# Six row buffers in the heads' output product, and an earlier start and split in the two layers' small products

## The chip, the cores and the metric

The kernel runs on all 8 cores of one Trainium2 chip. Each core computes one of the 8 rows of the batch, with the same program and without any exchange between cores. The metric is the device time of one execution in microseconds (us), that of the slowest core. A profiled execution lists each core's span, from its first to its last instruction; the trace read here is that of the slowest one, core 6.

## What is computed

The reference is a decoder of two layers with a norm behind each half. Layer 0 is a gated scan and a product with ternary weights, layer 1 an attention with relative positions, and then, as its second half, a stack of two local attention layers, each with a feed-forward part. Only two places matter here. The first is the end of the attention with relative positions:

```python
ctx = jnp.transpose(ctx, (0, 2, 1, 3)).reshape(b, s, d)
return ctx @ W_out + b_out                  # then x = _layernorm(x + that)
```

The second is the start of each of the two local layers (N = 2048 rows per core, 8 heads of 64):

```python
h = shift_token(x)                          # the second 512 columns come from the row before
qkv = h @ wqkv
q, k, v = jnp.split(qkv, 3, axis=-1)
q = l2norm(q) * qs                          # each head's row divided by its length
k = l2norm(k) * ksc
q, k = rotary_xpos(q, k)                    # q * cos * scale + rotate_half(q) * sin * scale; k with / scale
```

## The kernel before

The program is a chain of stages. Each stage writes one instruction stream per engine by hand; engines are ordered by semaphores alone, and a stage ends when all five engines have come to its end. Inside an engine the instructions run in the order in which the code issues them, and so do the DMAs of one queue: SP has its own queue, POOL (GpSimd) another. PE is TensorE, DVE VectorE, ACT ScalarE.

**The heads' output product, `stage_rel_out`.** It goes over 16 tiles t of 128 rows. PE projects a tile (`project`, 16 products and 2 for the bias), DVE adds it to x and takes the row moments (`summed`), ACT makes the norm's factors and writes the normed row twice: in bf16 into `xh` (its semaphore is `xh_ok`) and in place into `xt[t]` (`norm`). The next stage wants the rows transposed, with their second 512 columns moved down by one row. So SP transposes the first 512 columns of `xh` by DMA into `xb` (`turn_lo`, semaphore `lo_in`); POOL moves the second 512 columns by three DMAs into `xs`, one row lower (`move`, `xs_in`), and writes the tile out for later (`spill`); and SP transposes `xs` into `u` (`turn_hi`, `hi_in`). SP issues lo of tile i, then hi of tile i-2. There are four `xh` and three `xs`: ACT's `norm(t)` waits until `turn_lo(t-4)` and the moves of tiles t-4 and t-3 have landed, and POOL's `move(t)` waits until `turn_hi(t-3)` has landed. POOL issues the loads of the next layer's weights (`load_qk`, 8 DMAs) before the first move.

**The small products, `stage_qkv_rotary`.** It runs twice, once for each layer L (`l0_`, `l1_`). There are 32 steps n, 16 of k and then 16 of q, each a 128 x 512 tile. In step n PE multiplies (8 products into `pm`), ACT copies the result to bf16 (`raw`) and squares it (`sq`); one step later PE rotates the copy by a product with `rotm` (`rotate`) and sums the squares per head (`norm_sum`, into 8 rows of PSUM). POOL multiplies the copy by the cosine table `T1` (`straight`) and DVE the rotated tile by the sine table `T2` (`turn`); POOL adds the two into `hb` (`both`). Four steps make a group m, and the lengths of a group take this way: DVE clips the sums (`clip`), ACT inverts them (`invert`), DVE splits the inverse into a high and a low bf16 part in `ihl` (`split`, semaphore `hilo`), PE spreads them over 128 rows into the single PSUM tile `sps` (`spread_inv`, `spread`), and DVE multiplies step n-8's tile by them (`scale`, `done`). `spread_inv` of a step waits for `scale` of the step before, since `sps` is one buffer. DVE's step n is `scale(n-8)` and `turn(n-1)`; where n is a multiple of 4, `split((n-8)//4)` stands ahead of them and `clip` behind.

The tables of k and of q are four DMAs of 512 KB on SP's queue: cosk, sink, cosq, sinq. DVE waits for the q table's last half, multiplies all four by the per-row factors `qsc` (two instructions for each of k and q), then gives POOL its signal (`tab`), clears the ones' columns of `V` and the two `ihl`, and only then comes to `turn(0)`.

After the 32 steps PE multiplies the 16 tiles of v; the last 8 `spread_inv` stand between the first of these.

Of the kernel before, what the change touches and what calls it, by code (L numbers as in the profile page):

```python
# [8 lines left out]
BF16 = mybir.dt.bfloat16  # L9
# [1244 lines left out]
def stage_rel_out(c):  # L1254

    nc, dram = c.nc, c.dram
    xt, hb, pm = c.xt, c.hb, c.pm
    x_back = c.sem("r_xback")
# [8 lines left out]
    xs_in = [c.sem(f"r_oxs{k}") for k in range(3)]  # L1267
    lo_in = [c.sem(f"r_olo{k}") for k in range(4)]
    hi_in = [c.sem(f"r_ohi{k}") for k in range(3)]
    with ExitStack() as es:  # L1270
# [9 lines left out]
        xh = [loc(f"xh{k}", (128, D), BF16) for k in range(4)]  # L1280
        xs = [loc(f"xs{k}", (128, 512), BF16) for k in range(3)]
        pA = [pm[:, 0:1024], pm[:, 1024:2048]]

        def moves(t):

            return 48 * (t // 3 + 1) - (16 if t % 3 == 0 else 0)

        with nc.Block() as block:

            @block.sync  # L1290
            def _(q):
                def turn_lo(t):
                    q.wait_ge(xh_ok, t + 1)
                    q.dma_start_transpose(out=wide(c.XB[:, 0:4 * T])[:, :, 128 * t:128 * (t + 1)], in_=xh[t % 4][:, 0:512]).then_inc(lo_in[t % 4], 16)

                def turn_hi(t):
                    q.wait_ge(xs_in[t % 3], moves(t))
                    q.dma_start_transpose(out=wide(c.U[:, 4 * T:8 * T])[:, :, 128 * t:128 * (t + 1)], in_=xs[t % 3][:]).then_inc(hi_in[t % 3], 16)
# [10 lines left out]
                for k in range(4):  # L1309
                    q.wait_ge(lo_in[k], 16 * (NTT // 4))  # L1310
                for k in range(3):
                    q.wait_ge(hi_in[k], 16 * ((NTT - k + 2) // 3))
# [1173 lines left out]
```

## Time and profile before

| what | value |
|---|---|
| three runs | 3302.26, 3476.82 and 3552.93 us, median 3476.82 |
| profiled execution | 3277.8 us, span of its slowest core 3276.2 us (cores 3257.2 to 3276.2) |
| PE busy over the span | 2793.5 us, 85% |
| heads' output product, from PE's first product to the next stage's first DMA | 1477.07 to 1564.62 |
| small products of layer 0, PE | 1568.31 to 1710.02 (its last product starts at 1708.99 in a row of four, 1.03 us) |
| small products of layer 1, PE's first | 2428.87 |

The three runs lie 0.7%, 6.1% and 8.4% above the profiled execution. Everything below is read from the profiled one, on its own clock: 0 is the first instruction of core 6. A start and a length in the timeline are those of one instruction, or of several like it in a row where the line ends in x and a number above 1.

### The profile page before, as it was taken

How to read it: one execution, taken by the hardware profiler on the slowest of the kernel's cores; microseconds unless marked ns; L12 is line 12 of the kernel's file. 1: busy time of each engine (PE TensorE's matmuls, PEld its weight loads, DVE VectorE, ACT ScalarE, POOL GpSimd, SP SyncE). 2: the span in 40 equal slices, each digit the busy share in tenths (PEclk: the TensorE clock that was granted, in tenths of full speed). 3: DMA queues.
4: the chain of work that ended last, by engine and by line, in shares of the span. 5: the costliest groups of instructions: out<-in, count | busy, mean ns of one | idle time of the engine just before them, and what ended most of it. 6: DMA issues, size and time to landing. Idle time of an engine off the chain costs nothing. (4 is left out here: it accounts for less than half of the span.)

```text
span 3276.2 us, 46128 instructions; the slowest of 8 cores (3257.2 to 3276.2 us)
## 1 busy us (share of the span) xinstructions
PE 2793.5 (85%) x14219; PEld 1255.5 (38%) x14219; DVE 1551.2 (47%) x2683; ACT 1520.8 (46%) x2023; POOL 620.5 (19%) x717
## 2 busy tenths in 40 slices
PE   6982969978888888947788879999978797899999
PEld 3431423334444444423233334444432343344443
DVE  4887853444555555546446751111136477211114
ACT  2873764247777777736336641110024476211104
POOL 3000220001111011104540122212037011532200
PEclk9996989979999999878895669999989756899999
DMA  5233372145666666549206662223030266433322
GB/s 152 49 55 119 65 169 101 53 121 160 170 167 165 169 163 175 145 100 245 56 15 101 121 121 40 39 39 52 1 65 1 51 124 122 80 83 75 57 38 103
DMA packets 446757, 321.50 MB, mean 98 GB/s; under 512 B 291377, under 2 KB 406858, under 8 KB 443674
## 3 DMA queue, kind: packets, MB, share of 16 engines
q1 hardware_dynamic: 393488, 210.37, 25.5%
q0 software_dynamic: 50272, 107.83, 17.8%
q8 instruction: 126, 2.06, 0.3%
q14 instruction: 109, 0.89, 0.1%
q10 hardware_dynamic: 2762, 0.34, 0.1%
HBM read 229.49 MB, written 86.57 MB: 96 GB/s over the span
## 5 line engine op out<-in xcount | busy, mean ns | idle before, releaser
L1143 ACT ACTIVATE xb<-pm 128x1024 bf16<-128x1024 f32 x512 | 504.9, 1022 | 99.3 <-PE pm L1003 60.7
L2002 ACT ACTIVATE l_Pb<-u,R 128x640 bf16<-128x640 f32 (+4 forms) x256 | 186.6, 755 | 133.1 <-DVE R L1926 86.3
L1926 DVE CUSTOM_DVE_ANT_0 u<-pm,l_cn 128x640 f32<-128x640 f32 (+4 forms) x256 | 186.7, 738 | 91.7 <-PE pm L1857 62.6
L1003 PE MATMUL pm<-R 65*128 65x512 bf16 (+3 forms) x640 | 188.8, 355 | 30.8 <-ACT Pn L1138 23.8
L2151 PE MATMUL pm<-xb,l_w1b 128*128 128x512 bf16 x648 | 168.0, 382 | 24.3 <-PEq L1809 24.3
L1001 PE MATMUL pm<-R 65*128 65x512 bf16 (+3 forms) x576 | 176.5, 368 | 10.8 <-ACT Pn L1138 7.5
L2158 PE MATMUL pb<-xb,l_w1b 128*128 128x512 bf16 x672 | 173.5, 381 | 0.0
L2158 PE MATMUL pb<-u,l_w1b 128*128 128x512 bf16 x672 | 172.5, 379 | 0.0
L2151 PE MATMUL pm<-u,l_w1b 128*128 128x512 bf16 x648 | 168.1, 382 | 0.0
L1857 PE MATMUL pm<-hb 64*128 64x512 bf16 (+3 forms) x448 | 151.3, 422 | 19.2 <-DVE R L1926 16.9
L2214 DVE SCALAR_TENSOR_TENSOR hb<-pb,l_b1c,hb 128x2048 bf16<-128x2048 f32 x16 | 37.6, 2351 | 183.4 <-PE pb L2158 183.4
L1877 PE MATMUL pb<-R,u 128*128 128x65 bf16 x1104 | 102.7, 235 | 24.8 <-DMA u<-l_Pb 24.7
L2200 ACT ACTIVATE hb<-pm,l_b1c 128x512 bf16<-128x512 f32 x64 | 38.7, 688 | 182.3 <-PE pm L2151 182.3
L1889 PE MATMUL pb<-R,xb 128*128 128x512 bf16 x256 | 110.6, 581 | 14.2 <-DMA xb<-u 5.2
L1028 PE MATMUL pb<-xb,VE 128*65 128x512 bf16 x384 | 119.0, 399 | 0.0
L1877 PEld LDWEIGHTS pb<-R,u 128*128 128x128 bf16 x1104 | 77.4, 124 | 108.4 <-issue 107.4
L1151 DVE COPY qst<-pb 128x512 f32<-128x512 f32 x128 | 87.7, 685 | 63.2 <-DMA sc_qre<-qst 50.1
L1026 PE MATMUL pb<-xb,VE 128*66 128x512 bf16 x384 | 112.4, 382 | 0.0
L1159 DVE TENSOR_TENSOR pm<-pm,X 128x960 f32<-128x960 f32 (+1 forms) x64 | 76.8, 1199 | 68.1 <-PE pm L984 67.8
L690 PE MATMUL pm<-xb,R 128*128 128x512 bf16 x384 | 96.6, 389 | 14.4 <-DMA selq<-c_selq 14.4
L1138 ACT ACTIVATE Pn<-pm 128x960 bf16<-128x960 f32 (+1 forms) x64 | 63.8, 997 | 85.4 <-DVE pm L1159 81.5
L2151 PEld LDWEIGHTS pm<-xb,l_w1b 128*128 128x128 bf16 x648 | 63.5, 98 | 101.8 <-issue 26.3
(358 smaller groups left out, 5469.0 us busy)
## 6 DMA issues: line engine op xcount, KB each, us to landing
sc_qre<-qst SPq DMA_DIRECT2D x128, 256.0 KB, 3.1
X<-sc_qre SPq DMA_DIRECT2D x64, 512.0 KB, 4.7
l_w1b<-l1f_w POOLq DMA_DIRECT2D x42, 512.0 KB, 5.2
X<-x SPq DMA_DIRECT2D x32, 512.0 KB, 17.2
sc_e<-Pn SPq DMA_DIRECT2D x64, 256.0 KB, 2.9
X<-sc_zi POOLq DMA_DIRECT2D x32, 512.0 KB, 6.3
Pr<-sc_e SPq DMA_DIRECT2D x64, 128.0 KB, 3.3
sc_y<-X POOLq DMA_DIRECT2D x16, 512.0 KB, 4.7
```

The lines of the kernel that those rows point to most:

```text
L1001: m = q.matmul(o[:, 0:left], KR[h % 2][:, 128 * kt:128 * (kt + 1)], Qs[h % 2][:, q0:q0 + left], start=True, stop=True)
L1003: m = q.matmul(o[:, left:512], KL[h % 2][:, 128 * kt:128 * (kt + 1)], Qs[h % 2][:, q0 + left:q0 + 512], start=True, stop=True)
L1026: q.matmul(o, v66, a_tile(g, kt, 0, 512), start=first, stop=False)
L1028: q.matmul(o[0:65, :], v65, a_tile(g, kt, 0, 512), start=False, stop=False)
L1143: q.activation(out=a_tile(g, 2 * u, 0, 1024), in_=SB[n % 2], func=AF.Exp).then_inc(p_exp)
L1857: t = q.matmul(S[n % 2][:, lo:hi], lq, kk[r0:r0 + 64, 128 * ks[0] + lo:128 * ks[0] + hi], start=True, stop=True)
L1877: t = q.matmul(op[half % 2][:, 65 * (h % 4):65 * (h % 4) + 65], PT[n % NPT][:, 128 * i:128 * (i + 1)], V[kt][:, 65 * h:65 * h + 65], start ...
L1889: m = q.matmul(wp, XB[:, T * (4 + d) + 128 * t:T * (4 + d) + 128 * (t + 1)], wo[d][:, o:o + 512], start=(d == 0), stop=(d == 3))
L1926: q.tensor_tensor_reduce(out=sb[n % NSB][:, 0:w], in0=S[n % 2][:, 0:w], in1=cn[:, 640 - w:640], scale=1.0, scalar=1e30, op0=OP.add, op1=OP ...
L2002: q.activation(out=Pb[n % NPB][:, 0:w], in_=sb[n % NSB][:, 0:w], func=AF.Exp, scale=-1.0, bias=mn[:, n % 4:n % 4 + 1]).then_inc(p_exp)
L2151: t = q.matmul(pm[0:M, blk(nb)], w[:, d * M:(d + 1) * M], hsh[d][:, blk(nb)], start=(d == 0), stop=(d == 7))
L2158: t = q.matmul(pb[0:M, blk(nb)], w[:, (8 + d) * M:(9 + d) * M], hsh[d][:, blk(nb)], start=(d == 0), stop=(d == 7))
```

## The change

In `stage_rel_out` there are six `xh` and six `xs` (`NX = 6`); `xs` now lies in the upper half of `xb`, and hi follows lo at a distance of three tiles. In `stage_qkv_rotary` the k tables have their own semaphore, are scaled first, and POOL starts on them; the q tables are scaled, and the ones of `V` written, in DVE's step 10; POOL waits for the q tables in its step 16; and `split(m)` stands in DVE's step 4m+7, no longer in step 4m+8.

```diff
+    NX = 6
-        xh = [loc(f"xh{k}", (128, D), BF16) for k in range(4)]
-        xs = [loc(f"xs{k}", (128, 512), BF16) for k in range(3)]
+        xh = [loc(f"xh{k}", (128, D), BF16) for k in range(NX)]
+        xs = [c.XB[:, 4 * T + 512 * k:4 * T + 512 * (k + 1)] for k in range(NX)]
...
-                for i in range(NTT + 2):
+                for i in range(NTT + 3):
                     if i < NTT:
                         turn_lo(i)
-                    if i >= 2:
-                        turn_hi(i - 2)
+                    if i >= 3:
+                        turn_hi(i - 3)
...
                 def move(t):
                     q.wait_ge(xh_ok, t + 1)
-                    if t >= 3:
-                        q.wait_ge(hi_in[t % 3], 16 * (t // 3))
+                    if t >= NX:
+                        q.wait_ge(hi_in[t % NX], 16 * (t // NX))
...
                 def norm(t):
-                    if t >= 4:
-                        q.wait_ge(lo_in[t % 4], 16 * (t // 4))
-                        q.wait_ge(xs_in[(t - 4) % 3], moves(t - 4))
-                        q.wait_ge(xs_in[(t - 3) % 3], moves(t - 3))
+                    if t >= NX:
+                        q.wait_ge(lo_in[t % NX], 16 * (t // NX))
+                        q.wait_ge(xs_in[(t - NX) % NX], moves(t - NX))
+                        q.wait_ge(xs_in[(t - NX + 1) % NX], moves(t - NX + 1))
...
+    tab_in = [c.sem(P + f"tabin{k}") for k in range(2)]
                 for k, (a, b) in enumerate((("c_cosk", "c_sink"), ("c_cosq", "c_sinq"))):
-                    q.dma_start(out=T1[k], in_=dram[a]).then_inc(ld, 16)
-                    q.dma_start(out=T2[k], in_=dram[b]).then_inc(ld, 16)
+                    q.dma_start(out=T1[k], in_=dram[a]).then_inc(tab_in[k], 16)
+                    q.dma_start(out=T2[k], in_=dram[b]).then_inc(tab_in[k], 16)
...
                 for n in range(34):
                     if n >= 2:
                         both(n - 2)
+                    if n == 16:
+                        q.wait_ge(tab, 2)
                     if n < 32:
                         straight(n)
...
-                q.wait_ge(ld, 80)
-                for k, f in ((0, 1.0), (1, -8.0)):
+                def table(k, f):
+                    q.wait_ge(tab_in[k], 32)
                     q.tensor_scalar(out=T1[k], in0=T1[k], scalar1=qsc[:, 2 * k:2 * k + 1], scalar2=f, op0=OP.mult, op1=OP.mult)
-                    t = q.tensor_scalar(out=T2[k], in0=T2[k], scalar1=qsc[:, 2 * k + 1:2 * k + 2], scalar2=f, op0=OP.mult, op1=OP.mult)
-                t.then_inc(tab)
-                for tt in range(NTT):
-                    q.memset(V[tt].rearrange("p (h e) -> p h e", e=65)[:, :, 64:65], 1.0)
+                    q.tensor_scalar(out=T2[k], in0=T2[k], scalar1=qsc[:, 2 * k + 1:2 * k + 2], scalar2=f, op0=OP.mult, op1=OP.mult).then_inc(tab)
                 for k in range(2):
                     q.memset(ihl[k][:], 0.0)
+                q.wait_ge(ld, 16)
+                table(0, 1.0)
                 q.drain()
                 for n in range(1, 40):
-                    if n >= 8 and n % 4 == 0:
-                        split((n - 8) // 4)
+                    if 7 <= n < 39 and n % 4 == 3:
+                        split((n - 7) // 4)
                     if n >= 8:
                         scale(n - 8)
                     if n < 33:
                         turn(n - 1)
                         if n % 4 == 0:
                             clip(n // 4 - 1)
+                    if n == 10:
+                        table(1, -8.0)
+                        for tt in range(NTT):
+                            q.memset(V[tt].rearrange("p (h e) -> p h e", e=65)[:, :, 64:65], 1.0)
+                        q.drain()
```

Where the order of instructions moves, it reads so. SP's queue in the heads' output product, the first transposes, before (`xb<-ro_xh` is lo, `u<-ro_xs` is hi, the last digit is the buffer):

```order
L1294 DMA_TRANSPOSE xb<-ro_xh0 128x4x128
L1294 DMA_TRANSPOSE xb<-ro_xh1 128x4x128
L1294 DMA_TRANSPOSE xb<-ro_xh2 128x4x128
L1298 DMA_TRANSPOSE u<-ro_xs0 128x4x128
L1294 DMA_TRANSPOSE xb<-ro_xh3 128x4x128
L1298 DMA_TRANSPOSE u<-ro_xs1 128x4x128
```

and after (the `xs` lie in `xb` now, so hi reads `u<-xb`):

```order
L1295 DMA_TRANSPOSE xb<-ro_xh0 128x4x128
L1295 DMA_TRANSPOSE xb<-ro_xh1 128x4x128
L1295 DMA_TRANSPOSE xb<-ro_xh2 128x4x128
L1295 DMA_TRANSPOSE xb<-ro_xh3 128x4x128
L1299 DMA_TRANSPOSE u<-xb 128x4x128
L1295 DMA_TRANSPOSE xb<-ro_xh4 128x4x128
```

One more lo stands ahead of the first hi, and from there on every lo is one place earlier against the hi's.

DVE at the start of the small products of layer 0, before (`xb<-xb,l0_qsc` is the scaling of one table, `l0_t2` is `turn`):

```order
L1697 TENSOR_SCALAR xb<-xb,l0_qsc 128x2048
L1698 TENSOR_SCALAR xb<-xb,l0_qsc 128x2048
L1697 TENSOR_SCALAR xb<-xb,l0_qsc 128x2048
L1698 TENSOR_SCALAR xb<-xb,l0_qsc 128x2048
L1701 MEMSET R0 128x8 x15
L1701 MEMSET l0_V 128x8
L1703 MEMSET l0_ihl0 40x512
L1703 MEMSET l0_ihl1 40x512
L1688 TENSOR_TENSOR l0_t2_0<-pb,xb 128x512
```

and after:

```order
L1705 MEMSET l0_ihl0 40x512
L1705 MEMSET l0_ihl1 40x512
L1701 TENSOR_SCALAR xb<-xb,l0_qsc 128x2048
L1702 TENSOR_SCALAR xb<-xb,l0_qsc 128x2048
L1691 TENSOR_TENSOR l0_t2_0<-pb,xb 128x512
```

Two scalings and 16 of the memsets have left the place ahead of `turn(0)`, and two memsets stand ahead of the wait.

DVE from its step 10 to its step 12 in layer 0, before (`hb<-hb,pb` is `scale`, CAST and the TENSOR_TENSOR into `l0_ihl` are `split`, `l0_nr<-pb` is `clip`):

```order
L1693 TENSOR_TENSOR hb<-hb,pb 128x512
L1688 TENSOR_TENSOR l0_t2_1<-pb,xb 128x512
L1693 TENSOR_TENSOR hb<-hb,pb 128x512
L1688 TENSOR_TENSOR l0_t2_0<-pb,xb 128x512
L1679 CAST l0_ihl1<-l0_nr 8x512
L1681 TENSOR_TENSOR l0_ihl1<-l0_nr,l0_ihl1 8x512
L1693 TENSOR_TENSOR hb<-hb,pb 128x512
L1688 TENSOR_TENSOR l0_t2_1<-pb,xb 128x512
L1673 TENSOR_SCALAR l0_nr<-pb 8x512
```

and after:

```order
L1696 TENSOR_TENSOR hb<-hb,pb 128x512
L1691 TENSOR_TENSOR l0_t2_1<-pb,xb 128x512
L1701 TENSOR_SCALAR xb<-xb,l0_qsc 128x2048
L1702 TENSOR_SCALAR xb<-xb,l0_qsc 128x2048
L1721 MEMSET R0 128x8 x15
L1721 MEMSET l0_V 128x8
L1682 CAST l0_ihl1<-l0_nr 8x512
L1684 TENSOR_TENSOR l0_ihl1<-l0_nr,l0_ihl1 8x512
L1696 TENSOR_TENSOR hb<-hb,pb 128x512
L1691 TENSOR_TENSOR l0_t2_0<-pb,xb 128x512
L1696 TENSOR_TENSOR hb<-hb,pb 128x512
L1691 TENSOR_TENSOR l0_t2_1<-pb,xb 128x512
```

The split has moved ahead of one `scale` and one `turn`, and in this one group the q tables and the memsets stand directly ahead of it.

## Rows read from the trace of the kernel before

**Rows 1.** Stretches of the heads' output: busy by engine, granted clock, DMA share, GB/s

```profile
1490.00:1505.00 15.00, 15.00 (x71) 6.80 (x70) 10.94 (x20) 11.76 (x20) 5.90 (x11) 1.00 1.09 255
...
1535.00:1550.00 15.00, 7.04 (x33) 2.99 (x31) 7.99 (x15) 10.35 (x20) 8.47 (x16) 0.91 1.12 242
1550.00:1565.00 15.00, 0.00 (x0) 0.00 (x0) 0.00 (x0) 2.24 (x2) 4.24 (x8) 0.50 0.78 172
```

**Rows 2.** Waits in 1477:1565: in total, times, longest

```profile
POOL ro_xs L1321 <- DMA u<-ro_xs: 29.6, 8, 12.4
...
ACT ro_xh L1402 <- DMA ro_xs<-ro_xh: 9.6, 5, 3.3
```

**Rows 3.** Timeline, end of the heads' output: DVE's, ACT's, POOL's, SP's last rows

```profile
1545.10 0.15 DVE L350 TENSOR_SCALAR ro_sc<-ro_mv 128x1 f32<-128x1 f32 x1
...
1549.87 1.24 ACT L1402 ACTIVATE ro_xh<-X,ro_sc 128x1024 bf16<-128x1024 f32 x1 [2.30 <-DMA ro_xs<-ro_xh]
...
1553.19 7.08 SPq L1298 DMA_TRANSPOSE u<-ro_xs  x3
1564.62 0.34 SPq L1549 DMA_DIRECT2D l_qsc<-l1f_qk  x1
...
1555.35 0.55 POOL L1321 DMA_DIRECT2D ro_xs<-ro_xh  x1 [0.16 <-issue]
```

**Rows 4.** DMA issues in 1564:1590, layer 0's tables: KB, us to landing

```profile
xb<-c_sink SPq DMA_DIRECT2D x1, 512.0 KB, 10.0
...
xb<-c_sinq SPq DMA_DIRECT2D x1, 512.0 KB, 11.8
```

**Rows 5.** Timeline, layer 0's start: sink's issue, DVE, `straight`, PE's third rotation

```profile
1565.95 0.43 SPq L1553 DMA_DIRECT2D xb<-c_sink  x1
...
1578.83 0.75 DVE L1697 TENSOR_SCALAR xb<-xb,l_qsc 128x2048 bf16<-128x2048 bf16 x1 [33.58 <-DMA xb<-c_sinq]
...
1581.55 0.56 DVE L1701 MEMSET R<- 128x8 bf16 x15
...
1581.79 2.26 POOL L1572 TENSOR_TENSOR l_t<-l_w1b,xb 128x512 f32<-128x512 bf16 x2 [16.17 <-DVE xb L1698]
...
1584.19 0.59 PE L1592 MATMUL pb<-l_w1b,l_rotm 128*128 128x512 bf16 x1 [5.46 <-DVE l_t L1688]
```

**Rows 6.** Timeline, layer 0's first split: POOL's `both(3)`, DVE, PE

```profile
1591.74 1.27 POOL L1577 TENSOR_TENSOR hb<-l_t 128x512 bf16<-128x512 f32 x1
...
1593.66 0.69 DVE L1688 TENSOR_TENSOR l_t<-pb,xb 128x512 f32<-128x512 f32 x1 [1.66 <-PE pb L1592]
...
1598.92 0.37 PE L1606 MATMUL pb<-l_ihl,sel8h 40*128 40x512 bf16 x1 [0.93 <-DVE l_ihl L1681]
```

**Rows 7.** Waits in 1568:1712, PE for the splits (columns as in Rows 2)

```profile
PE pb L1606 <- DVE l_ihl L1681: 11.4, 8, 2.0
```

**Rows 8.** Timeline, two of PE's spreads, ACT's second inverse, DVE's scale

```profile
1604.47 0.39 PE L1606 MATMUL pb<-l_ihl,sel8h 40*128 40x512 bf16 x1
...
1607.25 0.39 PE L1606 MATMUL pb<-l_ihl,sel8h 40*128 40x512 bf16 x1
...
1602.19 0.72 ACT L1648 ACTIVATE l_nr<-l_nr,cmisc 8x512 f32<-8x512 f32 x1
...
1607.82 0.69 DVE L1693 TENSOR_TENSOR hb<-hb,pb 128x512 bf16<-128x512 bf16 x1 [1.50 <-PE pb L1606]
```

**Rows 9.** The split's two lines, both layers: ns least/median/most

```profile
L1679 DVE CAST l_ihl<-l_nr x16: 404/800/1323, 1596.6 to 2548.5; 8x512 bf16<-8x512 f32 x16
...
L1681 DVE TENSOR_TENSOR l_ihl<-l_nr,l_ihl x16: 680/1594/1602, 1597.2 to 2549.0; 8x512 bf16<-8x512 f32 x16
```

**Rows 10.** A stretch of layer 0's small products (columns as in Rows 1)

```profile
1625.00:1630.00 5.00, 4.88 (x13) 1.50 (x13) 1.88 (x3) 1.59 (x3) 2.14 (x2) 0.66 0.01 3
```

**Rows 11.** Timeline, layer 1's start: PE's third rotation

```profile
2445.19 0.59 PE L1592 MATMUL pb<-l_w1b,l_rotm 128*128 128x512 bf16 x1 [5.15 <-DVE l_t L1688]
```

More of the change, by code:

```diff
@@ L1266, in stage_rel_out @@
     y_done = c.sem("r_oy")
-    xs_in = [c.sem(f"r_oxs{k}") for k in range(3)]
-    lo_in = [c.sem(f"r_olo{k}") for k in range(4)]
-    hi_in = [c.sem(f"r_ohi{k}") for k in range(3)]
+    xs_in = [c.sem(f"r_oxs{k}") for k in range(NX)]
+    lo_in = [c.sem(f"r_olo{k}") for k in range(NX)]
+    hi_in = [c.sem(f"r_ohi{k}") for k in range(NX)]
     with ExitStack() as es:
@@ L1293, in turn_lo @@
                     q.wait_ge(xh_ok, t + 1)
-                    q.dma_start_transpose(out=wide(c.XB[:, 0:4 * T])[:, :, 128 * t:128 * (t + 1)], in_=xh[t % 4][:, 0:512]).then_inc(lo_in[t % 4], 16)
+                    q.dma_start_transpose(out=wide(c.XB[:, 0:4 * T])[:, :, 128 * t:128 * (t + 1)], in_=xh[t % NX][:, 0:512]).then_inc(lo_in[t % NX], 16)
                 def turn_hi(t):
-                    q.wait_ge(xs_in[t % 3], moves(t))
-                    q.dma_start_transpose(out=wide(c.U[:, 4 * T:8 * T])[:, :, 128 * t:128 * (t + 1)], in_=xs[t % 3][:]).then_inc(hi_in[t % 3], 16)
+                    q.wait_ge(xs_in[t % NX], moves(t))
+                    q.dma_start_transpose(out=wide(c.U[:, 4 * T:8 * T])[:, :, 128 * t:128 * (t + 1)], in_=xs[t % NX][:]).then_inc(hi_in[t % NX], 16)
                 q.dma_start(out=bB[:], in_=bass.AP(dram["b_out"].tensor, 0, [[0, 96], [1, D]])).then_inc(ld, 16)
@@ L1303, in _ @@
                     q.dma_start(out=c.xr[4 + j], in_=bass.AP(dram["sc_xspill"].tensor, j * 128 * T, [[T, 128], [1, T]])).then_inc(x_back, 16)
-                for i in range(NTT + 2):
+                for i in range(NTT + 3):
                     if i < NTT:
                         turn_lo(i)
-                    if i >= 2:
-                        turn_hi(i - 2)
[L1309 to L1312, printed above, removed]
+                    if i >= 3:
+                        turn_hi(i - 3)
+                for k in range(NX):
+                    q.wait_ge(lo_in[k], 16 * ((NTT - k + NX - 1) // NX))
+                    q.wait_ge(hi_in[k], 16 * ((NTT - k + NX - 1) // NX))
             @block.gpsimd
@@ L1318, in move @@
                     q.wait_ge(xh_ok, t + 1)
-                    if t >= 3:
-                        q.wait_ge(hi_in[t % 3], 16 * (t // 3))
-                    q.dma_start(out=xs[t % 3][1:113, :], in_=xh[t % 4][0:112, 512:1024]).then_inc(xs_in[t % 3], 16)
-                    q.dma_start(out=xs[t % 3][113:128, :], in_=xh[t % 4][112:127, 512:1024]).then_inc(xs_in[t % 3], 16)
+                    if t >= NX:
+                        q.wait_ge(hi_in[t % NX], 16 * (t // NX))
+                    q.dma_start(out=xs[t % NX][1:113, :], in_=xh[t % NX][0:112, 512:1024]).then_inc(xs_in[t % NX], 16)
+                    q.dma_start(out=xs[t % NX][113:128, :], in_=xh[t % NX][112:127, 512:1024]).then_inc(xs_in[t % NX], 16)
                     if t:
-                        q.dma_start(out=xs[t % 3][0:1, :], in_=xh[(t - 1) % 4][127:128, 512:1024]).then_inc(xs_in[t % 3], 16)
+                        q.dma_start(out=xs[t % NX][0:1, :], in_=xh[(t - 1) % NX][127:128, 512:1024]).then_inc(xs_in[t % NX], 16)
                 def spill(t):
@@ L1397, in norm @@
                     row_rates(q, c, mv[t % 2], sc[t % 2])
-                    if t >= 4:
-                        q.wait_ge(lo_in[t % 4], 16 * (t // 4))
-                        q.wait_ge(xs_in[(t - 4) % 3], moves(t - 4))
-                        q.wait_ge(xs_in[(t - 3) % 3], moves(t - 3))
-                    q.activation(out=xh[t % 4][:], in_=xt[t], func=AF.Identity, scale=sc[t % 2][:, 0:1], bias=sc[t % 2][:, 1:2]).then_inc(xh_ok)
+                    if t >= NX:
+                        q.wait_ge(lo_in[t % NX], 16 * (t // NX))
+                        q.wait_ge(xs_in[(t - NX) % NX], moves(t - NX))
+                        q.wait_ge(xs_in[(t - NX + 1) % NX], moves(t - NX + 1))
+                    q.activation(out=xh[t % NX][:], in_=xt[t], func=AF.Identity, scale=sc[t % 2][:, 0:1], bias=sc[t % 2][:, 1:2]).then_inc(xh_ok)
                     q.activation(out=xt[t], in_=xt[t], func=AF.Identity, scale=sc[t % 2][:, 0:1], bias=sc[t % 2][:, 1:2]).then_inc(y_done)
```

2 lines of the change are left out of this document (1 added, 1 removed).

## The prediction

> **What bounds the kernel now.** The page has PE busy for 85% of the span, and its chain of waits reaches back only into the last feed-forward part, so it says nothing of the two places that change. I went to each place by its own stretch: first the stretches (who is busy), then the waits (who is late), then the timeline (by how much).
>
> In the heads' output product PE is through by 1542 (7.04 us busy from 1535 on, then none) [rows 1] and is nobody's bound. POOL waits 29.6 us in total for a hi transpose to free an `xs`, and ACT 9.6 us for moves to free an `xh` [rows 2]. At the end DVE is done with the last tile at 1545.25, ACT writes its `xh` only at 1549.87, POOL moves it at 1555.35, the last three hi's are issued until 1560.27, and the next stage begins at 1564.62 [rows 3]. Against the buffers as the cause stands the DMA share: 1.09 and 1.12 in the steady stretches, at about 250 GB/s; the 16 DMA engines always have something in flight, and only the last stretch, at 0.78, leaves some free [rows 1].
>
> In the small products PE is the bound with holes in it. It loses 5.46 us at the start of layer 0, waiting for `turn(0)`, which waits for the tables [rows 5], and 5.15 us at the same place of layer 1 [rows 11]. Then it waits for the split in front of each of the 8 groups, 11.4 us in total, 2.0 at most [rows 7]; layer 1 repeats this pattern. Between, one step takes 2.78 us, from spread to spread (1604.47 to 1607.25) [rows 8].
>
> **The change part by part.**
>
> *Six buffers.* At best every wait behind the last tile goes: ACT begins 4.62 sooner (1545.25 for 1549.87), and POOL moves the tile when it is written (1551.11) and not at 1555.35, 4.24 sooner: 8.9 together. At worst lo of a later tile now stands ahead of each hi, and the last hi comes one such transpose later, 7.08/3 = 2.4 [rows 3]; a move has the same spills ahead of it as before, so I see no further loss. The same bytes pass the same DMA engines, and the nearest row for what can be gained is what these had free: 15 x (1 - 0.78) = 3.3 us in the last stretch [rows 1], part of which is the barrier behind the last landing. I take 2 us, between -2.4 and 8.9. The Trainium skill, Trainium Kernel Development and Optimization, section Key Constraints, has DMAs of the SP, ACT and POOL queues share the same 16 engines, so that issuing from several saves issue time only. By that rule this term is 0, and the sum 2 less; the share above 1 agrees with it.
>
> *k tables first, start of each layer.* The last k table lands at 1565.95 + 10.0 = 1576.0 [rows 4, 5]; DVE now begins there and not at 1578.83, 2.8 sooner. It gives POOL the signal after two scalings instead of four, two of up to 0.75 us fewer, 1.3 by the timeline's overlap. POOL's first `straight` so moves 4.1 sooner, from 1581.79 to 1577.7. With the memsets gone too, `turn(0)` ends at about 1577.7 + 0.7 = 1578.4; PE comes to its waiting rotation at 1584.19 - 5.46 = 1578.7 [rows 5], and the wait is gone. What is late next is POOL. In front of the first split it was not yet: `both(3)` ended at 1593.01, and `turn(5)` began at 1593.66, for PE [rows 6]. With all of POOL 4.1 sooner, `turn(5)` follows `both(3)` at 1588.9 and ends at 1589.6, the split comes directly behind (0.80 + 1.59 [rows 9]) and is done at 1592.0, and the first spread starts near 1592.4 instead of 1598.92 [rows 6]: 6.5 sooner, with the first split wait in it. `turn(6)`, now behind the split, costs PE 0.5 at its rotation. I take 6.0 per layer; the ends are 4.1, POOL's shift alone, and 6.5.
>
> *Split a step sooner.* The other seven waits of a layer are 11.4 - 0.9 = 10.5 [rows 6, 7]. In its new place the split meets a DVE that is free for 1.50 us per step [rows 8]. It takes 2.4 at the median, so `scale` behind it starts 0.9 late. It may be late: it starts 0.57 behind the spread, lasts 0.69, and the next spread needs it 2.78 behind the first [rows 8], so 1.52 late costs PE nothing. With the longest CAST and subtraction, 1.32 + 1.60 = 2.92 [rows 9], it is 1.42 late, still inside. I take all 10.5; the low end is 7, if each keeps 0.5.
>
> *q tables and memsets in step 10.* They had lain under the wait at the start; now two scalings of 0.75 and 0.6 of memsets [rows 5] stand ahead of the second split. With it that is 1.5 + 0.6 + 2.4 = 4.5 us, less the 1.50 free and the 1.52 allowed: PE waits 1.5 once per layer for `scale(3)`. But POOL works beside it there. The split's subtraction takes 0.68 in its fastest case and 1.59 at the median [rows 9], 2.3 times as long; so lengthened, the scalings take 3.4 and the wait is 3.4. I take 2.7, nearer to that end, since POOL hardly pauses in that stretch. The Trainium skill, GPSIMD Engine Reference, section Specifications, says that GpSimd shares its SBUF interfaces with VectorE, and that they contend when a DVE instruction runs in a two-port mode or has two SBUF inputs. This speaks against moving the scalings under POOL's work; the spread of the subtraction agrees, no row shows a scaling beside POOL, and uncontended the sum would be 1.2 us per layer better. POOL's wait for the q tables in step 16 costs nothing: they are scaled five steps earlier.
>
> *Clock.* Behind two of the split waits the granted clock is 0.66 for 5 us [rows 10], some at the lower level of 1.2 GHz; that loses 5 x 0.34 = 1.7 each, 3.4 per layer. If the waits go, so may these. One new wait remains, so I take 1.7, between 0 and 3.4.
>
> *Sum.* A layer: 6.0 + 10.5 - 2.7 + 1.7 = 15.5. Two layers and the buffers: 31 + 2 = 33. The profiled execution took 3277.8, so **3244.8**, 1.0% less. The low ends give -2.4 + 2 x (4.1 + 7 - 3.4) = 13, that is 3265; the high ends 8.9 + 2 x (6.5 + 10.5 - 1.5 + 3.4) = 47, that is 3231. The median of the three runs lies 6.1% above the profiled execution; from it the same gain leads to 3444, from the lowest run to 3269.
>
> **The rivals.**
>
> *The buffers did hold the heads' output.* Then the term is 8.9 and the time 3238. For it speak POOL's 29.6 us of waiting; against it a DMA share above 1 all through.
>
> *The split only changes its wait.* DVE gains 1.50 + 1.52 = 3.02 us of room, and the split at its longest needs 2.92: 0.1 us to spare. If DVE is later than that, `spread_inv` waits for `scale` instead of for the split, and the seven waits stay under another name. A layer then keeps 6.0 - 2.7 = 3.3, and the time is 3277.8 - 2 - 6.6 = 3269. This is the change not doing what it says.
>
> *Slower: DVE stands behind the split.* The split now comes two steps behind its `clip` instead of three, and waits for ACT's inverse; behind it in DVE's queue are `scale` and `turn`, for which PE waits. In the rows the second inverse is done at 1602.91 and DVE would be free for it at 1607.82 - 1.50 = 1606.32 [rows 8]: 3.4 to spare. If the inverse came late by x, PE would lose x - 0.6 in each of 14 groups (3.02 of room less 2.4). The change turns into a loss when 14 (x - 0.6) outweighs 33 less the clock's 3.4, from x = 2.7; at two steps, x = 5.6, it costs 70 and the time is 3318. Against it: ACT waits itself for the clip, which doesn't move, and comes 3.4 us too early.
>
> **How the numbers follow.** The forecast, with its own range of 3231 to 3265, has 0.50; the buffers 0.08, the changed wait 0.12, the slower case 0.03. That is 0.73 for the program as its profiled execution shows it. The other 0.27 is for the figure on record being, like the one before, the median of runs that scatter from 3302 to 3553: then it lies near 3444, and 1% about it reaches 3480. The range goes from 3225, 0.2% under the likeliest one's low end, to 3480 and leaves out a tenth or less. A measurement of this kernel can tell about 2%, 66 us, from no change; no case gains that much, and the slower one loses 1.2%. So within 2% has 0.87; 0.09 for faster and 0.04 for slower are what scattered runs can make of it, faster being likelier as the gain is real in most cases.
>
> **What the profile after would show.** PE's wait of 5 us at the third rotation gone in both layers, POOL's first `straight` 4 us nearer to the stage's first DMA. No wait of PE for the split behind the first group, and one wait of 1.5 to 3.4 us at the fifth spread. The small products' PE time, 1568.3 to 1710.0, some 15.5 shorter. In the heads' output ACT and POOL without waits for buffers, but the stage as long as before to 2 us, at a DMA share still above 1. Wrong would be: spreads that wait for `scale` in every group (3269), heads' output shorter by 6 or more (3238), DVE idle for ACT's inverse (slower), or a scaling in step 10 that takes no more than 0.75 (a little faster).

## The result, and the profile after

| | before | after |
|---|---|---|
| median of 8 runs each | 3336.18 us (3274.44 to 3552.93) | 3264.64 us (3234.51 to 3442.11) |
| profiled execution | 3277.8 us | 3251.89 us |
| span of the slowest core, and the mean of the 8 cores | 3276.2, 3267.5 | 3250.3, 3231.7 |

The ratio of the times is **0.9868, 95% interval 0.9825 to 0.9912**: 1.3% faster, and no change lies outside the interval. Against the 3277.8 us of the profiled execution before, the ratio means 3234.5 us (3220.4 to 3249.0). The medians and ranges hold disturbed executions that the ratio leaves out; two profiles below are such ones too: e7's, on all cores, which is why it decides nothing, and e8's, on the cores 4 to 7, where the cores 0 to 3 alone give the same stages within 0.3 us (93.5, 128.2 and 128.9 us).

Where it came from is read by stages, since the slowest core is a different one in each run. A stage is taken from its first transfer on SyncE to that of the next (layer: to the next stage's first weights on GpSimd), core by core, and averaged over the 8 cores. The heads' output product went from 96.3 to 94.2 us, layer 0's small products and what surrounds them from 148.0 to 132.1, layer 1's from 148.2 to 132.5: 2.1 + 15.9 + 15.8 = 33.8 us (36.0 in a second profile of the same kernel, e12 below). The 714 us between the layers stayed within 1.2.

**Heads' output.** Stretches of the kernel after on core 4, columns as in [rows 1]:

```profile
1498.56:1513.56 15.00, 15.00 (x71) 6.78 (x70) 10.93 (x20) 11.94 (x21) 6.36 (x12) 1.00 1.12 277
...
1528.56:1543.56 15.00, 11.38 (x53) 4.98 (x51) 11.32 (x20) 12.52 (x20) 7.16 (x14) 1.00 1.25 237
1543.56:1558.56 15.00, 0.00 (x0) 0.00 (x0) 0.00 (x0) 2.87 (x4) 5.53 (x11) 0.53 1.01 242
```

The waits of that stretch, beside [rows 2]:

```profile
POOL xb L1321 <- DMA u<-xb: 22.1, 5, 9.8
...
DVE X L1380 <- PE pm L1350: 13.5, 16, 1.9
...
ACT ro_xh L1402 <- DMA xb<-ro_xh: 0.3, 1, 0.3
```

SP's own waits for POOL's moves in 1477:1565, before (core 6) and after (core 4):

```profile
SPq L1297 <- DMA ro_xs<-ro_xh: 14.4, 7, 6.3
...
SPq L1298 <- DMA xb<-ro_xh: 1.4, 1, 1.4
```

And the timeline's last rows, beside [rows 3]:

```profile
1543.01 0.15 DVE L350 TENSOR_SCALAR ro_sc<-ro_mv 128x1 f32<-128x1 f32 x1
...
1544.42 1.24 ACT L1402 ACTIVATE ro_xh<-X,ro_sc 128x1024 bf16<-128x1024 f32 x1 [0.24 <-issue]
...
1554.50 2.75 SPq L1295 DMA_TRANSPOSE xb<-ro_xh  x1
1557.34 5.16 SPq L1299 DMA_TRANSPOSE u<-xb  x4
1564.79 0.34 SPq L1550 DMA_DIRECT2D l_qsc<-l1f_qk  x1
```

ACT's wait for buffers is gone (9.6 to 0.3), POOL's is not (29.6 to 22.1). ACT's last `xh` follows DVE's last instruction by 1.41 us where it was 4.77. But from that `xh` to the next stage it is now 1564.79 - 1544.42 = 20.4 us, where it was 1564.62 - 1549.87 = 14.8 [rows 3], with the DMA share above 1 until 1558. Core 4 is the longest here: the mean of the 8 cores is 17.9 after and 15.0 before (15.8 in e12), so a part of what ACT gained was lost behind it. SP's queue shows where: it hardly waits for moves any more (14.4 to 1.4 us), and still it issues the last `lo` only at 1554.50, 8.8 us behind the end of ACT's `xh`, since its transposes go out one after the other, 1.2 to 4.0 us each from 1506 on.

**Layer 0.** The timeline's rows on core 4 beside [rows 5, 6], and the fifth spread with what DVE does ahead of it:

```profile
1577.93 0.75 DVE L1701 TENSOR_SCALAR xb<-xb,l_qsc 128x2048 bf16<-128x2048 bf16 x1 [11.96 <-DMA xb<-c_sink]
1579.57 2.26 POOL L1573 TENSOR_TENSOR l_t<-l_w1b,xb 128x512 f32<-128x512 bf16 x2 [13.78 <-DVE xb L1702]
1580.35 0.38 PE L1595 MATMUL pb<-l_w1b,l_rotm 128*128 128x512 bf16 x1 [1.22 <-DVE l_t L1691]
...
1594.06 0.39 PE L1609 MATMUL pb<-l_ihl,sel8h 40*128 40x512 bf16 x1
...
1601.84 1.14 DVE L1701 TENSOR_SCALAR xb<-xb,l_qsc 128x2048 bf16<-128x2048 bf16 x1
1602.90 1.75 DVE L1702 TENSOR_SCALAR xb<-xb,l_qsc 128x2048 bf16<-128x2048 bf16 x1
1604.63 0.57 DVE L1721 MEMSET R<- 128x8 bf16 x15
...
1605.38 0.56 DVE L1682 CAST l_ihl<-l_nr 8x512 bf16<-8x512 f32 x1
1606.02 1.60 DVE L1684 TENSOR_TENSOR l_ihl<-l_nr,l_ihl 8x512 bf16<-8x512 f32 x1
1607.65 0.69 DVE L1696 TENSOR_TENSOR hb<-hb,pb 128x512 bf16<-128x512 bf16 x1
...
1608.48 0.37 PE L1609 MATMUL pb<-l_ihl,sel8h 40*128 40x512 bf16 x1 [3.08 <-DVE hb L1696]
```

The third rotation waits 1.22 us and not 5.46. The eight waits for the split are gone from the list of waits; one wait of 3.08 for `scale(3)` is there in their place, behind the scalings of step 10. In layer 1 the same spread waits 2.26:

```profile
2461.06 0.37 PE L1609 MATMUL pb<-l_ihl,sel8h 40*128 40x512 bf16 x1 [2.26 <-DVE hb L1696]
```

Behind layer 0's wait the granted clock falls, the one time within the 24 spreads that follow the first (core 4, columns as in [rows 1]):

```profile
1609.06:1614.06 5.00, 5.00 (x14) 1.50 (x14) 2.45 (x5) 2.25 (x4) 3.73 (x4) 0.66 0.00 0
1614.06:1619.06 5.00, 5.00 (x21) 1.75 (x19) 3.43 (x6) 1.60 (x4) 4.58 (x4) 1.00 0.01 2
```

It is the same 0.66 as in [rows 10], a part of it at the lower level of 1.2 GHz: 14 products in 5 us where 21 fit. In e12 the same wait in layer 1 (3.09 us, core 4) has no such fall behind it.

### The profile page after: what moved, and what is told of

The parts are those of the page before. It is cut to its first block and busy times, and to the rows that moved or that the text cites. A ratio compares the mean times of both kernels' runs of the same rounds, so it can differ in the third digit from the quotient of the medians.

```text
span 3250.3 us, 46132 instructions; the slowest of 8 cores (3200.3 to 3250.3 us)
## 1 busy us (share of the span) xinstructions
PE 2788.9 (86%) x14219; PEld 1255.8 (39%) x14219; DVE 1556.2 (48%) x2683; ACT 1521.7 (47%) x2023; POOL 623.1 (19%) x717
## 3 DMA queue, kind: packets, MB, share of 16 engines
q1 hardware_dynamic: 393488, 210.37, 26.4%
q0 software_dynamic: 50272, 107.83, 17.9%
## 5 line engine op out<-in xcount | busy, mean ns | idle before, releaser
L2011 ACT ACTIVATE l_Pb<-u,R 128x640 bf16<-128x640 f32 (+4 forms) x256 | 186.5, 755 | 131.9 <-DVE R L1935 87.5
L1001 PE MATMUL pm<-R 65*128 65x512 bf16 (+3 forms) x576 | 178.2, 371 | 10.9 <-ACT Pn L1138 7.5
L690 PE MATMUL pm<-xb,R 128*128 128x512 bf16 x384 | 96.3, 389 | 13.4 <-DMA selq<-c_selq 13.4
L1619 PE MATMUL pm<-xb,u 128*128 128x512 bf16 x256 | 69.2, 395 | 39.5 <-DMA l_rotm<-c_rot 39.5
```

The costliest lines, as they stand in the source:

```text
L1001: m = q.matmul(o[:, 0:left], KR[h % 2][:, 128 * kt:128 * (kt + 1)], Qs[h % 2][:, q0:q0 + left], start=True, stop=True)
L2011: q.activation(out=Pb[n % NPB][:, 0:w], in_=sb[n % NSB][:, 0:w], func=AF.Exp, scale=-1.0, bias=mn[:, n % 4:n % 4 + 1]).then_inc(p_exp)
```

## The experiments

Layer columns: the stage as defined above, mean of 8 cores. The last three, for layer 0: from TensorE's first product to the first spread, from there over 24 spreads, and from there to the last product of v.

| kernel | ratio to before (interval) | heads | layer 0 | layer 1 | start | 24 spreads | end |
|---|---|---|---|---|---|---|---|
| before | 1 | 96.3 | 148.0 | 148.2 | 32.4 | 81.3 | 28.8 |
| after | 0.9868 (0.9825, 0.9912) | 94.2 | 132.1 | 132.5 | 25.2 | 73.1 | 28.4 |
| e12, after again | 0.9886 (0.9829, 0.9943) | 92.8 | 131.7 | 132.0 | 25.2 | 73.0 | 28.3 |
| e1, buffers alone | none | 95.4 | 148.5 | 148.4 | | | |
| e2, tables alone | 1.0029 (0.9994, 1.0065) | 97.2 | 147.4 | 148.9 | 27.7 | 85.5 | 28.8 |
| e3, split alone | 0.9906 (0.9867, 0.9944) | 96.3 | 132.1 | 131.4 | 29.5 | 67.8 | 28.4 |
| e4, halves in 9, 10, 13, 14 | 0.9899 (0.981, 0.9988) | 95.1 | 129.0 | 129.9 | 25.3 | 70.1 | 28.3 |
| e8, halves in 2, 3, 5, 6 | none | 93.3 | 128.4 | 129.2 | 26.8 | 67.8 | 28.3 |
| e9, as e8, old split | 1.0004 (0.9975, 1.0033) | 93.8 | 145.3 | 145.1 | 28.8 | 82.2 | 28.8 |
| e10, halves in 2, 2, 3, 3 | 0.9862 (0.9796, 0.9928) | 94.3 | 127.5 | 126.7 | 26.4 | 67.7 | 28.3 |
| e11, as e10, late spills | 0.9868 (0.981, 0.9926) | 99.4 | 128.1 | 129.3 | 26.6 | 67.7 | 28.3 |

"None" is where there is no ratio.

**e1, the buffers alone.** `stage_rel_out` of the changed kernel in the kernel before:

```diff
+    NX = 6
...
-        xs = [loc(f"xs{k}", (128, 512), BF16) for k in range(3)]
+        xs = [c.XB[:, 4 * T + 512 * k:4 * T + 512 * (k + 1)] for k in range(NX)]
```

> The kernel before with the six buffers alone. Lengths are those of a stage, from its first SP DMA to the next stage's first, as a mean of the eight cores: 96.3 us for the heads' output before, 94.2 with the whole change. Theory (the DMA engines set the stage's end): 94 to 95 here, the two small products unchanged at 148, ratio 0.999. Rival (the buffers' waits set it, and something in the rest of the change hid that): 88 to 91. Second rival (the 2.1 us are chance among the cores): 96 again.

95.4 us, less by 0.9 in a stage that differs by some 9 us between cores. Seven profiles with six buffers and the full spill (after, e12, e1, e4, e8, e9, e10) lie at 92.8 to 95.4, mean 94.1; the three without (before, e2, e3) at 96.3 to 97.2, mean 96.6. The buffers are worth 2 to 2.5 us, and the rival of 8.9 falls.

**e2, the tables alone,** the split left in its old place and the buffers as before (the cut shows the split, against the changed kernel):

```diff
-                    if 7 <= n < 39 and n % 4 == 3:
-                        split((n - 7) // 4)
+                    if n >= 8 and n % 4 == 0:
+                        split((n - 8) // 4)
```

> The kernel before with the k tables first and the q tables and memsets in step 10, the split in its old place, four and three buffers. Small products take 148.0 and 148.2 us before, 132.1 and 132.5 after. Theory (each part takes away its own wait): the start's wait of PE goes, about 5 us per layer, the seven waits for the split stay at 1.5 each, and step 10 costs little, since the split does not stand right behind it: 142 to 144. Rival (the start's wait only turns into a longer wait for the first split): 147 to 148.

The theory of a gain by itself fell and the rival's figure held, its reason only in part. The start is 4.7 us shorter, the 24 spreads are 4.2 longer. On core 3 the wait for the first split is 2.39 us (0.93 before, [rows 6]) and that for the second, behind the scalings of step 10, 3.50, and the stretch of the 24 spreads runs at a lower mean clock. The kernel before over that stretch, core 6, columns as in [rows 1]:

```profile
1598.92:1680.24 81.32, 71.06 (x266) 24.13 (x267) 49.49 (x66) 32.89 (x59) 61.49 (x50) 0.96 0.01 1
```

And e2, core 3:

```profile
1598.11:1684.59 86.48, 75.27 (x267) 24.75 (x267) 51.37 (x84) 32.80 (x58) 62.13 (x50) 0.90 0.01 1
```

The same 267 products take PE 4.2 us longer. Of the 5.2 us between the two stretches this is most; the rest is idle time.

**e3, the split alone,** on the kernel before, so with all tables at the start:

```diff
-                    if n >= 8 and n % 4 == 0:
-                        split((n - 8) // 4)
+                    if 7 <= n < 39 and n % 4 == 3:
+                        split((n - 7) // 4)
```

> The kernel before with the split in its new place alone. Theory: PE's 11.4 us of waiting for the split go with the two stretches at the lower clock behind it (3.4), and there is no stall at step 10; the start stays. Small products 134 to 137 us for 148. Rival (spreads wait for the scaling instead): 144 to 148, with a wait of PE for DVE's scale in most groups.

More than expected: 16 to 17 us a layer, as much as the whole change. The stretch of the 24 spreads on core 6:

```profile
1619.72:1687.60 67.88, 67.68 (x267) 23.47 (x266) 50.41 (x66) 33.35 (x60) 61.22 (x50) 1.00 0.01 1
```

PE has no idle time left in it (67.68 of 67.88, where it was 71.06 of 81.32) and the clock is never lowered. So 81.32 - 71.06 = 10.3 us were waits, all given back, and 71.06 - 67.68 = 3.4 us were the clock behind two of them.

**e4, the changed kernel with step 10 spread out:** q's tables scaled in halves in the steps 9, 10, 13 and 14, the ones of `V` in step 12:

```diff
...
-                    if n == 10:
-                        table(1, -8.0)
+                    if n in (9, 10, 13, 14):
+                        half_table((9, 10, 13, 14).index(n))
+                    if n == 12:
                         for tt in range(NTT):
```

> The change as it is, but the q tables scaled in four halves in DVE's steps 9, 10, 13 and 14, and the memsets in step 12. Theory (the pile of 4.9 us ahead of one spread makes the wait of 2.3 to 3.1 us and the clock's drop behind it): the wait at the fifth spread goes, small products 127 to 129 us for 132.3, the whole some 8 us faster than the change. Rival (the scalings beside POOL cost what they cost wherever they stand): 131 to 133, with several short waits in place of the one.

129.0 and 129.9: 3 us less than the changed kernel, the 24 spreads 70.1 and not 73.1, with two waits of 1.33 and 0.77 left (core 3). Step 10 did cost PE, and a step under GpSimd's work has no room for half a table without a wait.

**e8, the halves in the gaps of the start** (steps 2, 3, 5 and 6, where DVE waits for POOL, the ones in step 1), and **e9, the same with the old split:**

```diff
...
-                    if n == 10:
-                        table(1, -8.0)
+                    if n in (2, 3, 5, 6):
+                        half_table((2, 3, 5, 6).index(n))
+                    if n == 1:
                         for tt in range(NTT):
```

> The changed kernel, but q's tables are scaled in halves in the steps 2, 3, 5 and 6, and the ones of V are set in step 1: there VectorE waits 1.2 to 2.3 us in each step for GpSimd (1.83 us for a row of hb, four times), so that the scalings have cover, and step 10 holds nothing extra. Theory: what the tables' early start gains (5 to 7 us between the first product and the first spread) was given back in step 10, as a wait of TensorE of 2 to 3 us and a stretch at the low clock behind it. Then the first spread comes 25 us after the first product, the 24 spreads from there take 67.7 us as in the version with the new split alone, and a layer takes 126 to 128 us, against 132 for the changed kernel; ratio to the kernel before 0.983 to 0.987. Rival: the start's gain is lost whatever stands in step 10, because the faster start only reaches the same limit sooner (GpSimd's pace, or the inverse lengths): then a layer takes 131 to 133 us and the ratio is that of the changed kernel, 0.987 to 0.991. A second rival: the scalings beside GpSimd at the start slow GpSimd's own rows there and move the first spread back by 2 us or more: 27 to 28 us to the first spread, 129 to 131 us a layer.

> The tables of the run before (q's scaled in the gaps of the steps 2 to 6), with the split of the lengths in its old place and the heads' output product of the changed kernel. It holds the tables' early start alone, without the pile in step 10. Theory: the start is worth its 5 us by itself; the spreads then take the 81.4 us they took in the kernel before, and a layer takes 142 to 144 us, against 148 before; ratio 0.994 to 0.997 with 2 us from the heads' output stage. Rival: with the old split the layer's length is set by the seven waits for the split, which grow by what the start saved: 147 to 149 us, ratio 0.998 to 1.001.

e8: the 24 spreads are back at 67.8, so what the changed kernel loses there (5.3 us in layer 0) is step 10's and nothing else's. The first spread comes at 26.8, 1.6 later than in the changed kernel: a part of the second rival holds, and a layer takes 128.4 and 129.2 where 126 to 128 was expected. In e9 the start alone gives 2.7 to 3.2 us a layer, halfway between theory and rival; the total shows none of it (1.0004, with 0.9975 still inside the interval).

**e10, earlier still:** two halves in each of the steps 2 and 3, the ones in step 5:

```diff
...
+                    if n in (2, 3):
+                        half_table(2 * n - 4)
+                        half_table(2 * n - 3)
+                    if n == 5:
                         for tt in range(NTT):
```

> The changed kernel with q's tables scaled in halves earlier still: two halves each in the steps 2 and 3, where VectorE waits 2.34 and 1.83 us, and the ones of V in step 5, so that nothing extra stands in the two steps ahead of the first split. Theory: the split of step 7 is no longer held up (the first spread waited 1.36 us for it with halves in the steps 5 and 6), the first spread comes 25 us after the first product and the 24 spreads from there keep their 67.8 us: 126 to 128 us a layer, 4.5 to 6 us less than the changed kernel in each; ratio to the kernel before 0.980 to 0.986. Rival: two halves in one step overrun the gap, GpSimd's rows beside them get longer, and the first spread stays at 26.5 to 27.5 us: 128 to 130 us a layer, as with halves in the steps 2, 3, 5 and 6.

127.5 and 126.7 us, 4.2 to 5.8 less than the changed kernel's two profiles: the theory, though the first spread comes at 26.4 and not at 25. What holds it up stands on DVE's timeline (core 3):

```profile
1584.03 0.75 DVE L1702 TENSOR_SCALAR xb<-xb,l_qsc 128x2048 bf16<-128x2048 bf16 x1
...
1586.15 2.81 DVE L1709 TENSOR_SCALAR xb<-xb,l_qsc 128x1024 bf16<-128x1024 bf16 x2
...
1589.48 2.18 DVE L1709 TENSOR_SCALAR xb<-xb,l_qsc 128x1024 bf16<-128x1024 bf16 x2
```

Two halves take 2.81 and 2.18 us beside POOL's first rows, where a whole table takes 0.75 with POOL idle; the four halves of that layer last 0.78 to 1.49 us each, and 0.87 to 0.89 in e8 (core 3), where one stands in a step. Why two in a row cost more, no run shows. The total against the kernel before is the lowest measured, 0.9862, but its interval covers that of the changed kernel on the same chip (0.9886). That e10 beats it rests on the stage lengths, some 9 to 10 us in two layers.

**e5 and e6, a thin spill** in the kernel before and in the changed one, for what bounds the heads' output:

```diff
-                    q.dma_start(out=bass.AP(dram["sc_y"].tensor, t * 128 * D, [[D, 128], [1, D]]), in_=xt[t]).then_inc(c.x_spill, 16)
+                    q.dma_start(out=bass.AP(dram["sc_y"].tensor, t * 128 * D, [[D, 128], [1, 64]]), in_=xt[t][:, 0:64]).then_inc(c.x_spill, 16)
```

> The kernel before, but in the heads' output product the spill of the normed rows carries 64 of the 1024 columns; the rest of that scratch is filled with x by a stage of its own at the program's start, so the total and the result are not to be compared, only the length of the heads' output stage. The spill is half of the bytes that the 16 DMA engines move there. Theory: that stage is bound by the bytes on the DMA engines (share 1.0 to 1.2 in most windows), so the landings get shorter and the waits for buffers of three and four shrink: 82 to 90 us instead of 96. Rival: the number of transfers and their issue on SyncE (a turned transfer of 5.2 us each at the end) set it, whatever their size: 94 to 97 us.

> The same thin spill in the changed kernel with its six buffers; again only the length of the heads' output stage counts. Theory of the bytes: 82 to 88 us instead of 94, and within 2 us of the kernel before with the thin spill, since buffers no longer matter where the transfers land sooner. Rival of the issue: 92 to 95 us. If the thin spill shortens this one by 6 us or more and the kernel before not, then the two limits, buffers and bytes, lay one behind the other.

89.5 and 87.5 us: 6.8 and 6.7 less. The spill is 16 x 512 KB, 8.4 of the 22 MB that the engines moved in the stage after, so less than the half that the expectation names. Bytes matter, as the theory had it. But the 2.0 us between the two kernels stayed, all that the theory allowed for, and it is not the bytes that pace the tiles. The changed kernel with the thin spill, core 4, columns as in [rows 1]:

```profile
1540.65:1555.65 15.00, 14.89 (x69) 6.77 (x70) 10.87 (x21) 12.17 (x20) 6.56 (x13) 1.00 1.24 173
...
1570.65:1585.65 15.00, 11.97 (x55) 5.25 (x54) 11.33 (x19) 12.45 (x20) 8.37 (x16) 1.00 0.59 115
1585.65:1600.65 15.00, 0.00 (x0) 0.00 (x0) 1.14 (x4) 3.16 (x5) 4.30 (x9) 0.55 0.39 83
```

Its waits:

```profile
POOL xb L1336 <- ACT ro_xh L1417: 33.7, 14, 8.6
...
DVE X L1395 <- PE pm L1365: 14.6, 16, 3.4
```

And SP's last transposes:

```profile
1588.46 1.19 SPq L1310 DMA_TRANSPOSE xb<-ro_xh  x1
1589.74 5.19 SPq L1314 DMA_TRANSPOSE u<-xb  x4
```

POOL waits for no transpose any more (26.1 us of that are left in e5), DVE waits for PE in each of the 16 tiles, and the DMA engines are half idle at the end. Then PE's products set the pace, here as in the changed kernel with its full spill (16 waits of DVE for PE, 13.5 us). Means of the 8 cores by parts of the stage, from its first transfer on:

| us | before | after | e12, after again | e5, thin before | e6, thin after |
|---|---|---|---|---|---|
| to PE's last product | 72.8 | 71.8 | 72.5 | 71.7 | 72.1 |
| DVE's last instruction to ACT's last `xh` | 4.1 | 1.4 | 1.4 | 2.6 | 1.4 |
| that `xh` to the next stage | 15.0 | 17.9 | 15.8 | 12.1 | 10.9 |

PE is through at the same time with four buffers or six, with the full spill or the thin one. The buffers take away ACT's wait ahead of its last `xh`; the bytes decide only the tail: 1598.02 - 1587.15 = 10.9 us with the thin spill, on every core. The rival of the issue has its part in what is left of it: the last `lo` goes out as soon as its `xh` is written, and it and the four `hi` behind it follow one another at 1.3 us each (the 5.2 us of the expectation are four of them).

**e7, the layer's weights loaded later,** behind tile 5's spill:

> The changed kernel with the weights of the layer's q and k products (16 transfers) issued on GpSimd behind tile 5's spill and not ahead of the first move. Only the length of the heads' output stage counts. Theory of the engines: the first moves start earlier, but TensorE's 16 tiles of 3.9 us set the stage until its 72nd us, and the landings behind them the rest, so that the stage takes 92 to 95 us as in the changed kernel. Rival: the moves run late from the first tile on because they stand behind that load (GpSimd's moves wait 22.1 us in all for turned transfers), and the delay is carried to the end: 88 to 91 us.

99.2 us, at a mean granted clock of 0.77 to 0.83 on the cores (0.89 in the profile after). It tells nothing of the question, which stays open.

**e11, e10 with the spills of the tiles 8 to 15 behind the last move:**

```diff
                 for t in range(NTT):
                     move(t)
-                    spill(t)
+                    if t < 8:
+                        spill(t)
+                for t in range(8, NTT):
+                    spill(t)
```

> The run before with the spills of the tiles 8 to 15 issued behind the last move in the heads' output product. The spill of all 16 tiles was worth 6.7 us of that stage (cut to 64 columns). Theory: the moves and turned transfers at the end no longer share the engines with the spill, the stage takes 88 to 91 us instead of 94, and the tables of layer 0 land 2 to 4 us later behind the spills: together 0 to 4 us less than the run before. Rival: the eight spills (4 MB, 17 to 18 us at the 237 to 260 GB/s of that stretch) only move into the start of layer 0 and hold up its tables and v's weights by as much as the stage gained: heads' output and layer 0 together as in the run before, within 2 us, or longer.

The rival's figure, as long or longer together, but not its way: layer 0 is no later (128.1), and the heads' output got longer, 99.4 us. The spills on core 4 (timeline, stretches of 1 us, then SP's wait at the stage's end):

```profile
1525.37 9.35 SPq L1299 DMA_TRANSPOSE u<-xb  x4
1526.17 4.23 POOL L1328 DMA_DIRECT2D sc_y<-X  x8
1545.05 0.35 SPq L1553 DMA_DIRECT2D l_qsc<-l1f_qk  x1
```

```profile
1540.00:1541.00 1.00, 0.00 (x0) 0.00 (x0) 0.00 (x0) 0.00 (x0) 0.00 (x0) 0.50 0.89 194
1541.00:1542.00 1.00, 0.00 (x0) 0.00 (x0) 0.00 (x0) 0.00 (x0) 0.00 (x0) 0.50 0.00 1
```

```profile
SPq L1312 <- DMA u<-xb: 6.4, 2, 6.2
```

The last turned transfers stand beside the eight spills and land late: 8.0 us behind their issue (median of the last five, core 4), where it was 2.5 in e10, and the last of them lands at 1541.5, when the last bytes have moved. SP waits for them 6.4 us (0.8 in e10) before the stage can end. So the spill, for which no instruction of this stage waits, lengthened it through the transposes that share the engines with it. From that landing to the next stage it is 3.5 us, and 1.1 in e10; that difference stays open.

**e12, the changed kernel again,** beside e10 and e11:

> The changed kernel itself, beside the other runs on one chip, so that their totals can be compared. Every theory expects the ratio of the result, 0.983 to 0.991, and layers of 131 to 133 us; if the early halves are worth 4.5 to 6 us a layer, it is 9 to 12 us slower than the run with them, 0.3%.

0.9886 and layers of 131.7 and 132.0, as expected.

## Why the prediction was right, and where it was wrong

**Wrong: what a measurement can tell.** The step that failed is the sentence "A measurement of this kernel can tell about 2%, 66 us, from no change". The interval of the ratio is 0.44% to either side, 14 us, and the forecast gain of 33 us is more than twice that. The gain did stay within 2% in size, but it is no "no change": my own cases with a gain of 15 us or more held most of the chance, so that a measured gain should have had most of it, where faster had 0.09. I had taken the scatter of the three runs for the resolution of a comparison.

**Right: the size, and the path to it.** 3244.8 was forecast, 3251.89 the profiled execution, 3234.5 by the ratio; 33 us the sum, 33.8 by stages (36.0 in e12). The terms of a layer, in layer 0's measure:

| term | forecast | measured | from |
|---|---|---|---|
| start, with the first wait for the split | 6.0 | 7.1 | start 32.4 to 25.2 |
| the other waits for the split | 10.5 | 10.3 + 0.4 | idle time of the 24 spreads; end 28.8 to 28.4 |
| stall of step 10 | -2.7 | -3.1 (layer 1 -2.3) | wait for `scale(3)` |
| clock | 1.7 | 1.7 | PE busy 71.06 to 69.38 |
| sum | 15.5 | 16.4 (stage: 15.9) | |

For the clock, the row of the changed kernel over its 24 spreads on core 4:

```profile
1594.06:1666.70 72.64, 69.38 (x267) 23.82 (x267) 54.12 (x85) 33.48 (x60) 63.94 (x52) 0.98 0.02 1
```

The clock term left the start out. From PE's first product to the first spread, on core 6 before and core 4 after:

```profile
1568.31:1598.92 30.61, 23.71 (x87) 8.35 (x87) 11.60 (x32) 11.81 (x21) 16.13 (x14) 0.84 0.44 99
1568.56:1594.06 25.50, 22.13 (x87) 7.98 (x87) 8.60 (x12) 11.08 (x19) 13.78 (x12) 0.94 0.54 119
```

The same 87 products take PE 1.6 us less at the higher granted clock, of the 5.1 us between the two stretches. Whether these 1.6 us shorten the layer or lie beside GpSimd's work, no run separates.

Of the details, POOL's first `straight` was to come 4.1 us sooner against the stage's first transfer. It came 1581.79 - 1564.62 = 17.2 behind it before and 1579.57 - 1564.79 = 14.8 after, 2.4 sooner, because the last table of k landed 11.7 us behind its issue and not 10.0. PE's third rotation came 4.0 sooner all the same.

**Right as a sum, not as shares: what each edit is worth.** The terms were read as if each edit brought its own. The experiments show a different account. The split alone brings 16 us a layer (e3): its waits, both stretches of low clock and 2.9 of the start. The tables first bring 4.3 us of start on top (29.5 to 25.2), and their other half, q in step 10, takes 5.3 back (67.8 to 73.1): the wait of 3.1, 1.7 of low clock behind it and 0.5 between. Together the two halves of that edit are worth nothing, or a little less. Read with the split in place, my terms come near this: 0.9 + 10.5 + 3.4 = 14.8 for the split (15.9 and 16.9 measured in the two layers) and the other 0.7 of 15.5 for the tables (0.0 and -1.1 measured). The errors of 1 to 2 us have opposite signs, so that the sum came so near is partly luck. My term for step 10 was near for the wait (2.7) and had its clock in another term, as the part that would not return. Without the new split the tables first gave nothing at all (e2), with q's tables out of step 10 some 3 us (e9).

**The price of a scaling beside POOL** decided step 10. The two took 1.14 + 1.75 = 2.89 us, against 1.5 alone and my upper bound of 3.4. The Trainium skill, GPSIMD Engine Reference, section Specifications, has GpSimd share its SBUF interfaces with VectorE and contend with some of its instructions; the scalings agree, and e10's halves more than that, at 0.78 to 1.49 us each where half of 0.75 is 0.4.

**Right in size, half right in reason: six buffers.** 2.1 us came (2 to 2.5 over all profiles), 2 was forecast, and the rival of 8.9 fell. My reason was that the DMA engines are full, and I had PE down as nobody's bound there. With over a third of the bytes taken away the buffers were still worth 2.0, and the tiles kept PE's pace, so it is PE that hides ACT's and POOL's waits up to its last product, and the landings behind the last tile that the bytes set. That the figure 2 came out is partly luck: it was taken from what the engines had free, and what came was ACT's last wait (4.1 to 1.4 us), less what SP's queue lost behind it. By the rule of the Trainium skill, Trainium Kernel Development and Optimization, section Key Constraints, that the queues' DMAs share 16 engines, the term would have been 0. The transposes that land late beside the spills in e11 agree with it; the 2 us that remain do not come from it.

**The rivals.** The split that only changes its wait did not happen: in e3 PE is busy for 67.68 of 67.88 us, so DVE's room of 3.0 us was enough for a split of 2.9. The slower case did not happen either: no wait of DVE for ACT's inverse is among the waits of that stretch.

## What to carry to other kernels

Before giving chances to faster and same, ask how closely single executions agree, not how far the runs scatter: here a gain of 1% was well resolved. When an edit takes work off a start and puts it under steady work, price the new place with the durations beside the engines that run there, and count the low clock behind the wait that it makes; splitting the work over idle gaps kept the gain that one pile gave back. A long wait of an engine that is ahead (29.6 us of POOL) says nothing of what its removal is worth; the tile pace of the bound engine and the tail behind its last tile do.

## What the hardware showed that I had not expected

A bf16 scaling of 128 x 1024 on VectorE took 0.78 to 1.49 us beside GpSimd's additions and products when two stood in one step (e10), and 0.87 to 0.89 with one in a step (e8; both layer 0, core 3), where half of a whole table's 0.75 alone is 0.4, while 15 memsets of 128 x 8 took 0.57 beside them and 0.56 alone. Taking 36% of the bytes (7.9 of 22 MB) from a stage whose DMA share stood at 1.0 to 1.25 in its steady stretches shortened it by 6.7 us of 94, 7%; the same moves landed in 3.2 us (median) instead of 5.8. Eight spills of 512 KB, for which no instruction of their stage waits, still held up its end: the turned transfers beside them landed 8.0 us behind their issue, where it was 2.5 (e11, e10).
